# A second, pixels-first copy of x as an input of a two-layer attention and convolution kernel

### What is the reference?

```python
# layer 0
h = gn(x)                                     # 32 groups of 4 channels
q, k, v = split(einsum('bchw,oc->bohw', h, w_qkv))      # 4 heads of 32
k = softmax(k, over the 16384 pixels)
context = einsum('bhdn,bhen->bhde', k, v)
x = x + einsum(w_out, einsum('bhde,bhdn->bhen', context, q)) + b_out
# layer 1
x = x + conv3x3(gn(x), weight)                # padding 1
```

### Which lines change?

x is given to the kernel a second time, laid out by the host as [image, block, 128 pixels, 8 pieces, 1 + 128 channels], with ones in the first column. It is loaded into `xt`, which now has 3 buffers, by one transfer of 516 KB (128 x 1032 x 4 bytes) for each block. The transposes of x in `turn` and their copies in `evict` go, and so does the memset of the ones. The PSUM bank of x's transposes becomes a second bank for those of the exponential. The loads of the ring of x no longer wait for the transposes, but for the key product. The head stage takes 10 blocks in place of 8 (it still transposes x on the tensor engine), and the products of its last blocks are put around the small products of the first group statistics. Some small matrices move into `native_win` to make room.

```diff
+TURNED = 3
-HEAD_BLOCKS = 8
+HEAD_BLOCKS = 10
 def first_step_events():
-    out = [("load_tile", 0), ("load_tile", 1)]
+    out = [("load_turned", 2), ("load_tile", 0), ("load_tile", 1), ("load_turned", 0), ("load_turned", 1)]
...
+        out += [("load_turned", b - 1 + TURNED)] if b else []
         out += [("turn", b, 1), ("evict", b, 1)]
...
 def step_events(q):
-        out += [("split_high", s), ("add_gram", s), ("split_low", s)]
+        out += [("split_high", s), ("add_gram", s), ("split_low", s), ("load_turned", s + TURNED)]
...
-        xt = sb("xt", [128, 2, 2 * SUB, GRAM])
+        xt = sb("xt", [128, TURNED, 2 * SUB, GRAM])
...
-        xt_ps, et_ps = wide_ps[:, 2, :], wide_ps[:, 3, :]
+        et_banks = (wide_ps[:, 2, :], wide_ps[:, 3, :])
...
+            def load_turned(s):
+                if s < 2:
+                    sp.wait_ge(cov_done, 1)
+                elif s >= TURNED:
+                    sp.wait_ge(gram_done, s - TURNED + 1)
+                    if not in_head(*divmod(s - TURNED, BLOCKS)):
+                        sp.wait_ge(part_low_ready, splits(s - TURNED))
+                q, b = divmod(s, BLOCKS)
+                sp.dma_start(xt[:, s % TURNED, :, :], x_turned[q, b]).then_inc(turned_loaded[s % TURNED], 16)
...
                         if at[0] < ALL_BLOCKS:
-                            sp.wait_ge(xt_done, 2 * (at[0] - RING) + 2)
+                            sp.wait_ge(key_done, at[0] - RING + 1)
                             load_block(at[0])
...
             def turn(s, h):
                 n = 2 * s + h
-                if n:
-                    pe.wait_ge(xt_ready, n)
-                for i in range(SUB):
-                    last = pe.transpose(xt_ps[:, i * 128:(i + 1) * 128],
-                                        x_ring[:, s % RING, h * HALF + i * 128:h * HALF + (i + 1) * 128], ident[:, :])
-                last.then_inc(xt_done, 1)
                 pe.wait_ge(exp_ready, s + 1)
-                if n:
-                    pe.wait_ge(et_ready, n)
+                if n >= 2:
+                    pe.wait_ge(et_ready, n - 1)
                 for i in range(SUB):
-                    last = pe.transpose(et_ps[:, i * 128:(i + 1) * 128],
+                    last = pe.transpose(et_banks[h][:, i * 128:(i + 1) * 128],
                                         e_block[:, s % 2, h * HALF + i * 128:h * HALF + (i + 1) * 128], ident[:, :])
                 last.then_inc(et_done, 1)
...
             def evict(s, h):
                 n = 2 * s + h
-                if s < 2:
-                    act.wait_ge(cov_done, 1)
-                else:
+                if s >= 2:
                     act.wait_ge(gram_done, s - 1)
-                    if not in_head(*divmod(s - 2, BLOCKS)):
-                        act.wait_ge(part_low_ready, splits(s - 2))
-                act.wait_ge(xt_done, n + 1)
-                act.activation(xt[:, s % 2, SUB * h:SUB * (h + 1), 1:GRAM], xt_ps.rearrange("n (s c) -> n s c", c=CH),
-                               ACT.Identity).then_inc(xt_ready, 1)
                 act.wait_ge(et_done, n + 1)
-                act.activation(et[:, s % 2, h, :, :], et_ps.rearrange("n (s c) -> n s c", c=CH), ACT.Identity).then_inc(et_ready, 1)
+                act.activation(et[:, s % 2, h, :, :], et_banks[h].rearrange("n (s c) -> n s c", c=CH), ACT.Identity).then_inc(et_ready, 1)
...
+    turned = np.ones((IMAGES, BLOCKS, 128, 2 * SUB, GRAM), np.float32)
+    turned[..., 1:] = x.reshape(IMAGES, CH, BLOCKS, 2 * SUB, 128).transpose(0, 2, 4, 3, 1)
```

More of the change, by code:

```diff
@@ L176, in first_step_events @@
         out += FIRST_TILE.get((0, b), [])
-    out += [("gram", BLOCKS - 1), ("add_gram", BLOCKS - 1), ("split_low", BLOCKS - 1), ("fold", 0, 0), ("pivot", 2)]
+    out += [("gram", BLOCKS - 1), ("add_gram", BLOCKS - 1), ("split_low", BLOCKS - 1),
+            ("load_turned", BLOCKS - 1 + TURNED), ("fold", 0, 0), ("pivot", 2)]
     return out
@@ L267, in step_events, with build @@
     return out
-def build(nc, x, w_key, w_value, w_query, w_out, b_out, w_top, w_middle, w_bottom, identity, group_mean, head_mask, out):
+def build(nc, x, x_turned, w_key, w_value, w_query, w_out, b_out, w_top, w_middle, w_bottom, identity, group_mean, head_mask, out):
     f32, f32r = mybir.dt.float32, mybir.dt.float32r
@@ L303, in build @@
         native_win = sb("native_win", [CH, 2, len(NATIVE_UNITS), QUADS, PADDED])
+        chain_sb, a_full, a_rows, second = (native_win[:, 1, 0, n, 1:1 + CH] for n in range(QUADS))
+        form = native_win[:, 1, 1, 0, 1:1 + CH]
         far_sb = sb("far_sb", [CH, HALF])
@@ L334, in build @@
         mask = sb("mask", [CH, CH])
-        chain_sb = sb("chain_sb", [CH, CH])
-        a_full = sb("a_full", [CH, CH])
-        a_rows = sb("a_rows", [CH, CH])
         a_dev = sb("a_dev", [CH, CH])
-        second = sb("second", [CH, CH])
-        form = sb("form", [CH, CH])
         moments = sb("moments", [CH, 2])
@@ L382, in build @@
         key_ps = wide_ps[:, 0:2, :].rearrange("c h n -> c (h n)")
-        xt_ps, et_ps = wide_ps[:, 2, :], wide_ps[:, 3, :]
-        last_cov_ps = xt_ps[:, 0:2 * CH]
-        head_banks, head_cov_ps = (xt_ps, et_ps), conv_ps[:, 0, 0:CH]
+        et_banks = (wide_ps[:, 2, :], wide_ps[:, 3, :])
+        last_cov_ps = et_banks[0][:, 0:2 * CH]
+        head_banks, head_cov_ps = et_banks, conv_ps[:, 0, 0:CH]
         mat_ps, cov_ps, vec_ps = gram_ps[:, 0:CH], gram_ps[:, 2 * CH:4 * CH], gram_ps[:, 192:192 + 32]
@@ L429, in build @@
         alpha_ready = sem("alpha_ready")
-        xt_done = sem("xt_done")
+        turned_loaded = [sem(f"turned_loaded{n}") for n in range(TURNED)]
         et_done = sem("et_done")
-        xt_ready = sem("xt_ready")
         et_ready = sem("et_ready")
@@ L475, in build @@
         stage_added = [sem(f"stage_added{n}") for n in range(2)]
-        CONSTANTS = 10
+        CONSTANTS = 9
         def rows(ap):
@@ L595, in _ @@
                         if at[0] < ALL_BLOCKS:
-                            sp.wait_ge(xt_done, 2 * (at[0] - RING) + 2)
+                            sp.wait_ge(key_done, at[0] - RING + 1)
                             load_block(at[0])
+                    elif what == "load_turned":
+                        if at[0] < ALL_BLOCKS:
+                            load_turned(at[0])
                     elif what == "load_stat":
@@ L704, in turn @@
                 n = 2 * s + h
-                if n:
-                    pe.wait_ge(xt_ready, n)
+                pe.wait_ge(exp_ready, s + 1)
+                if n >= 2:
+                    pe.wait_ge(et_ready, n - 1)
                 for i in range(SUB):
-                    last = pe.transpose(xt_ps[:, i * 128:(i + 1) * 128],
-                                        x_ring[:, s % RING, h * HALF + i * 128:h * HALF + (i + 1) * 128], ident[:, :])
-                last.then_inc(xt_done, 1)
-                pe.wait_ge(exp_ready, s + 1)
-                if n:
-                    pe.wait_ge(et_ready, n)
-                for i in range(SUB):
-                    last = pe.transpose(et_ps[:, i * 128:(i + 1) * 128],
+                    last = pe.transpose(et_banks[h][:, i * 128:(i + 1) * 128],
                                         e_block[:, s % 2, h * HALF + i * 128:h * HALF + (i + 1) * 128], ident[:, :])
@@ L733, in gram_product @@
                     pe.wait_ge(var_eps_ready, 2)
+                pe.wait_ge(turned_loaded[s % TURNED], 16 * (s // TURNED + 1))
                 for h in range(2):
-                    pe.wait_ge(xt_ready, 2 * s + h + 1)
                     pe.wait_ge(et_ready, 2 * s + h + 1)
                     for i in range(SUB):
-                        last = pe.matmul(gram_ps[:, 0:GRAM], et[:, s % 2, h, i, :], xt[:, s % 2, SUB * h + i, :],
+                        last = pe.matmul(gram_ps[:, 0:GRAM], et[:, s % 2, h, i, :], xt[:, s % TURNED, SUB * h + i, :],
                                          start=(h == 0 and i == 0), stop=(h == 1 and i == SUB - 1))
@@ L752, in moment_product @@
                     moments_ps = last_cov_ps
-                    pe.wait_ge(xt_ready, 2 * ALL_BLOCKS)
+                    pe.wait_ge(et_ready, 2 * ALL_BLOCKS - 1)
                 elif follower == BLOCKS:
@@ L849, in head_turn, with head_moments @@
                     last.then_inc(head_turned, 1)
-            def head_moments(n):
-                pe.wait_ge(head_moved, 2 * n + 2)
-                for i in range(2 * SUB):
+            def head_moments(n, h):
+                pe.wait_ge(head_moved, 2 * n + h + 1)
+                for i in range(SUB * h, SUB * (h + 1)):
                     last = pe.matmul(head_cov_ps, xt[:, n % 2, i, 1:GRAM], xt[:, n % 2, i, 1:GRAM],
                                      start=(n == 0 and i == 0), stop=(n == HEAD_BLOCKS - 1 and i == 2 * SUB - 1))
-                last.then_inc(cov_done if n == HEAD_BLOCKS - 1 else head_summed, 1)
+                if h:
+                    last.then_inc(cov_done if n == HEAD_BLOCKS - 1 else head_summed, 1)
```

(33 more changed lines are left out.)

### Where does the old version spend its time?

The page is one execution under the profiler, slowest core; times in us unless marked ns, Lnnn a source line. Parts: engine busy times, 40 slices in busy tenths (PEclk is TensorE's granted clock), DMA queues, the critical chain, the costliest instruction groups (busy, mean ns, idle before and its releaser), DMA issues.

```text
span 1717.8 us, 27558 instructions
## 1 busy us (share of the span) xinstructions
PE 1686.3 (98%) x9852; PEld 1430.2 (83%) x9852; DVE 1514.1 (88%) x2233; ACT 1256.9 (73%) x2022; POOL 78.8 (5%) x93
## 2 busy tenths in 40 slices
PE   7997999999999999999999999999999999999998
PEld 6776888888888888888888888888888888888765
DVE  6867899999999988998989989999898989988997
ACT  2666777878888788887888878887888667664442
POOL 1000000100000000000000000000000000000000
PEclk9999999999999999999999999999999999999999
DMA  7744477756767657766667758666567555654786
GB/s 301 246 134 140 135 222 231 215 177 229 211 207 219 203 191 235 215 207 191 208 212 224 215 163 251 211 208 210 172 219 214 166 151 180 176 158 146 206 237 167
DMA packets 68724, 343.62 MB, mean 200 GB/s; under 512 B 7664, under 2 KB 12016, under 8 KB 44272
## 3 DMA queue, kind: packets, MB, share of 16 engines
q1 hardware_dynamic: 58944, 275.60, 45.5%
q0 software_dynamic: 9072, 66.06, 19.3%
q10 hardware_dynamic: 576, 0.20, 0.0%
HBM read 207.62 MB, written 133.17 MB: 198 GB/s over the span
## 4 chain that ended last, share of the span: by engine, by line
PE 93%; DVE 5%; issue 1%; DMA 1%; ACT 1%; DVEq 0%; POOL 0%; ACTq 0%; POOLq 0%
PE conv_ps L625 15%; PE conv_ps L627 14%; PE conv_ps L626 14%; PE gram_ps L738 12%; PE gram_ps L766 7%; PE wide_ps L715 6%; PE wide_ps L708 6%; PE wide_ps L625 3%; PE wide_ps L627 3%; PE wide_ps L626 3%; PE conv_ps L680 2%; PE wide_ps L698 2%; PE gram_ps L771 1%; PE conv_ps L642 1%; PE conv_ps L854 1%
## 5 line engine op out<-in xcount | busy, mean ns | idle before, releaser
L625 PE MATMUL conv_ps<-win_hi,wc_hi 128*128 128x512 f32 x1104 | 464.9, 421 | 0.0
L627 PE MATMUL conv_ps<-win_hi,wc_lo 128*128 128x512 f32 x1104 | 441.2, 400 | 0.0
L626 PE MATMUL conv_ps<-win_lo,wc_hi 128*128 128x512 f32 x1104 | 440.7, 399 | 0.0
L910 ACT ACTIVATE xt<-wide_ps 128x512 f32<-128x512 f32 x256 | 152.0, 594 | 209.0 <-PE wide_ps L708 208.0
L738 PEld LDWEIGHTS gram_ps<-xt,et 128*128 128x128 f32 x2048 | 248.3, 192 | 13.2 <-issue 2.9
L738 PE MATMUL gram_ps<-xt,et 128*128 128x129 f32 x2048 | 251.2, 275 | 2.4 <-ACT et L913 2.0
L627 PEld LDWEIGHTS conv_ps<-win_hi,wc_lo 128*128 128x128 f32 x1104 | 208.6, 189 | 53.3
L625 PEld LDWEIGHTS conv_ps<-win_hi,wc_hi 128*128 128x128 f32 x1104 | 208.5, 189 | 42.4 <-issue 1.9
L626 PEld LDWEIGHTS conv_ps<-win_lo,wc_hi 128*128 128x128 f32 x1104 | 208.6, 189 | 42.2 <-issue 1.9
L945 ACT ACTIVATE win_hi<-points 128x1024 fp32r<-128x1024 f32 x184 | 195.7, 1064 | 44.5 <-DVE points L1285 35.0
L1290 DVE TENSOR_TENSOR win_lo<-points,win_hi 128x1024 fp32r<-128x1024 f32 x184 | 223.9, 1217 | 4.1 <-ACT win_hi L945 4.0
(11 more groups left out here) (195 smaller groups left out, 2578.7 us busy)
## 6 DMA issues: line engine op xcount, KB each, us to landing
x_ring<-in_x SPq DMA_DIRECT2D x128, 512.0 KB, 5.0
out<-far_sum SPq DMA_DIRECT2D x63, 1024.0 KB, 4.1
out<-stage POOLq DMA_DIRECT2D x63, 1024.0 KB, 11.8
x_pair<-in_x SPq DMA_DIRECT2D x114, 512.0 KB, 5.5
x_tile<-in_x SPq DMA_DIRECT2D x48, 1152.0 KB, 5.6
x_tile<-in_x SPq DMA_DIRECT2D x16, 1088.0 KB, 5.0
x_tile<-in_x SPq DMA_DIRECT2D x4, 512.0 KB, 12.1
points<-in_x SPq DMA_DIRECT2D x3, 512.0 KB, 9.5
```

Of the source, the lines that this page charges most:

```text
L625: pe.matmul(ps_out, w_hi, m_hi, start=start, stop=False)
L626: pe.matmul(ps_out, w_hi, m_lo, start=False, stop=False)
L627: return pe.matmul(ps_out, w_lo, m_hi, start=False, stop=stop)
L910: act.activation(xt[:, s % 2, SUB * h:SUB * (h + 1), 1:GRAM], xt_ps.rearrange("n (s c) -> n s c", c=CH), ACT.Identity).then_inc(xt_ready, 1)
```

### What were the times without the change?

| | before |
|---|---|
| time of the profiled execution | 1719.56 us |
| span of its profile | 1717.8 us |
| TensorE (PE) busy | 1686.3 us, 98% |
| VectorE (DVE) busy | 1514.1 us, 88% |
| ScalarE (ACT) busy | 1256.9 us, 73% |
| bytes moved by DMA | 343.62 MB, mean 200 GB/s |
| PE on the chain that ended last | 93% |
| of it the transposes of x (L708) | 6% |
| of it the transposes of the exponential (L715) | 6% |

### Faster or slower?

The edit saved 4.9% of the run time.

The changed kernel takes 1635.97 us (median of 4 runs, 1634.44 to 1636.97) against 1720.32 us for the kernel before beside it (4 runs, 1719.11 to 1721.87). The ratio is 0.9508, with a 95% interval of 0.9492 to 0.9525: 84 us or 4.9% faster. Its profiled execution took 1634.44 us, with a span of 1632.6 us.

A forecast was written before the change was run, and what follows sets the result against it. The prediction took TensorE to bound the kernel where the change acts. From 1720 us it took 105 us of departing transposes and added 25 us of new waits: 1640 us, range 1608 to 1685 us.

The forecast's parts named there:

- a gain of 105 us: Whole kernel: about 112 us of transposes of x leave TensorE, less about half of image 0's 14 us.
- 25 us of new waits: TensorE beside a nearly full VectorE in fixed order: 1.5 to 2% of about 1250 us given back, an estimate.
- TensorE bounds the kernel: Stretches amid the images: TensorE busy 199.74 and 199.88 of 200 us; 256 groups of 0.44 us leave, about 112 us.
- ScalarE's 150 us of copies: ScalarE loses 256 copies of x at 0.58 us, about 150 us, and falls further behind; no gain counted.
- VectorE, unchanged in work, would fill up to 97%: Stretches of 200 us shrink to about 186, of which VectorE needs 180 to 182; some 25 us of new waits.
- DMA would cost little: Loads: 128 more of 516 KB, 66 MB, raise the engines' share from 65% to about 80%; little wait expected.
- The prediction's way to the other side: DMA contention: loads and accumulating stores a little over 1 us late in 128 blocks, ending at 1725 us; slower: 0.06.
- Half of image 0's transposes would count: Image 0, TensorE busy 88.97 of 100 us: already idling, so perhaps half of its 14 us counts as gain.
- the head's two further blocks would trade even: Head stage: its two further blocks trade about as much work as they save, so no net term.
- no clock loss to speak of: TensorE in the two stretches amid the images, kernel before: practically no clock loss; no term for it in the sum.

### Why was the prediction right?

It said 1640 us, in a range of 1608 to 1685, from a gain of 105 us less 25 us of new waits; measured are 1636 us. The main cause is what it named: TensorE was full, and the change took 256 groups of four transposes, each 0.44 us from its start to the next group's, out of its stream. With these transposes put back alone, into a bank that nothing copies out, and everything else left as changed, the kernel took 1714.8 us: 79 of the 84 us were gone. Only the loads of x's first copy wait for the transposes again.

- TensorE bounds the kernel, and its transposes of x come out at 0.44 us a group. This held where TensorE was full. The five middle images went from 206.3 to 193.9 us each, 12.4 us less of the 14.1 that their 32 groups cost; the transposes alone, by the run that puts them back, account for 11.3 of it.
- ScalarE's 150 us of copies would bring nothing. They brought next to nothing, and they took less of ScalarE's time than said: its busy time fell by 117 us, as two copies in a row start 0.48 us apart (907.30 and 907.78 us) and not 0.58. In the kernel with the transposes put back ScalarE was at 151 of 200 us, and all of its relief, the second PSUM bank, the longer head and the rest together were worth about 6 us.
- VectorE, unchanged in work, would fill up to 97% and give some gain back. It rose to 191.4 of 200 us (96%) in the middle images and to 99.7 of 100 in image 1. With 0.9 us taken off one of its operations in each block, the changed kernel became 11.5 us faster; the same cut in the kernel before gave 1.2 us. So this mechanism is shown. But the transposes' price was 112 us and the gain 85 us by the profiles, and of the 27 us between them this explains 11, not the 25 that were put down to it.
- DMA would cost little. With seven eighths of the new loads left out the kernel was 3.8 us faster (the intervals overlap a little), 3 us of it in the first two images; the five middle images took 969.35 us against 969.33. The prediction's way to the other side had a slip in its sum: for contention to use up the gain, 85 us over 128 blocks, 0.66 us in each block would have been enough, not "a little over 1 us".
- Half of image 0's transposes would count, 7 us, and the head's two further blocks would trade even. This term was too small. Up to the third block of image 1 the transposes' price is 16.7 us (38 groups), and the gain was 3.6 us by the profiles of the two kernels and 6.6 us between the changed kernel and the one with the transposes put back; so 10 to 13 us stayed behind. A marker this early is good to some 3 us only (164.7 and 167.6 us in two profiles of kernels that are all but alike up to there). With 8 head blocks again the kernel took 1638.9 us, 3 us more, so that part of even this gain may be the longer head's; the intervals overlap.

So the mechanism was right, and that the forecast came within 4 us is in part luck: it held back 7 us for image 0 and 25 us for new waits, 32 in all, where 27 stayed behind, and the one term was too small by 3 to 6 us while the other was too large by some 14. Image 0's 13 us and VectorE's 11 leave some 3 us whose cause is open.

Why image 0 gave so little is read from the traces. It has no convolution beside it, and a block is a serial chain: key product, running maximum, exponential, while the next key product waits for the exponential, which reads the same PSUM banks. The prediction took TensorE to idle in image 0, from the 88.97 us of 100 between 100 and 200 us. Between 40 and 100 us it did not: it was nearly full before the change. What the change did there is in these lines: the stretch from 40 to 100 us, and TensorE's wait for the exponential ahead of a key product between 36 and 160 us (total, times, longest), the kernel before first in each pair.

```profile
40.00:100.00 60.00, 57.46 (x386) 45.68 (x385) 45.45 (x84) 37.81 (x66) 0.00 (x0) 1.00 0.72 223
40.00:100.00 60.00, 50.74 (x291) 36.04 (x290) 44.36 (x84) 26.77 (x44) 0.00 (x0) 0.97 0.91 316
```

```profile
PE wide_ps L698 <- ACT e_block L893: 2.5, 3, 1.7
PE wide_ps L714 <- ACT e_block L909: 9.3, 7, 1.8
```

Seven blocks of it, from key product to key product at about 49 us, took 5.49 us each before (49.19 to 87.62 us), 5.71 us after (49.30 to 89.27 us), 5.86 us after with the transposes put back (50.14 to 91.15 us), and 5.44 us with seven eighths of the new loads left out (49.37 to 87.45 us). So TensorE's own work in a block and the chain beside it had been almost equally long. When 0.88 us of transposes left a block, TensorE waited for the exponential in their place, and the traffic of the new loads added 0.27 us a block. The chain need not be that long: the changed kernel has blocks of 4.6 us too (66.87 to 71.48 us), where VectorE takes the maximum right behind the key product. This is its timeline in the block after, several engines, the wait before an operation in brackets:

```profile
71.48 1.98 PE L714 MATMUL wide_ps<-x_ring,wk_now 128*128 128x512 f32 x4
...
73.72 1.29 DVE L1058 BATCH_NORM_STATS2 x_stats<-x_pair 128x6 f32<-128x512 f32 x2 [0.39 <-DMA x_pair<-in_x]
...
74.93 1.27 DVE L1139 TENSOR_SCALAR_CACHE_REDUCE e_block<-wide_ps,neg_max 128x1024 f32<-128x1024 f32 x1
...
76.24 1.11 ACT L909 ACTIVATE e_block<-wide_ps,neg_max 128x1024 f32<-128x1024 f32 x1 [1.65 <-DVE e_block L1139]
...
77.40 1.98 PE L714 MATMUL wide_ps<-x_ring,wk_now 128*128 128x512 f32 x4 [1.28 <-ACT e_block L909]
```

The key product is over at about 73.4 us, but VectorE, in its fixed order, first waits for the load of the next image's statistics and takes them, and starts the maximum at 74.93. The exponential ends at 77.35, and TensorE, idle for 1.28 us, starts the next key product at 77.40. That another order on VectorE would let the gain out in image 0 was not tried.

Another part of what stayed behind was not in the prediction at all: the clock of TensorE. The prediction read "no clock loss to speak of" from the kernel before and had no term for it in the changed one. In the changed kernel the granted clock falls for a few microseconds behind the chain of small products, in five images between 200 us and the end of the transposes; in the kernel before it did so in two. Of the other kernels, those without the transposes of x have three (VectorE relieved), four (8 head blocks) and five (loads left out) such falls, those with the transposes one (put back) and two (the kernel before with VectorE relieved). Windows of the changed kernel, TensorE alone: window, length, busy, clock, DMA share and GB/s.

```profile
944.00:946.00 2.00, 1.72 (x10) 1.00 0.00 0
946.00:948.00 2.00, 2.00 (x19) 0.97 0.21 27
948.00:950.00 2.00, 2.00 (x9) 0.50 0.62 237
950.00:952.00 2.00, 2.00 (x9) 0.67 0.69 66
952.00:954.00 2.00, 2.00 (x12) 1.00 0.69 139
```

A clock of 0.50 is the level of 1.2 GHz in place of 2.4. A pair of 128 x 256 products and the pair after it start 0.85 us apart here and 0.44 us apart in the kernel before (998.68 and 999.12 us). These are the timelines' lines, the changed kernel's first:

```profile
948.51 1.06 PE L658 MATMUL conv_ps<-base,a_dev 128*128 128x256 f32 x2
949.36 0.63 PE L659 MATMUL conv_ps<-wc_made,a_dev 128*128 128x128 f32 x2
```

```profile
998.68 0.60 PE L642 MATMUL conv_ps<-base,a_dev 128*128 128x256 f32 x2
999.12 0.38 PE L643 MATMUL conv_ps<-wc_made,a_dev 128*128 128x128 f32 x2
```

Summed over windows of 5 us as length times one minus the clock, from the third block of image 1 to the end of the transposes, the shortfall is 6.8 us before, 12.0 us after, and 6.8 us with VectorE relieved; TensorE's idle time there is 3.7, 9.6 and 6.6 us. So the change's 11.1 us of idle time and lost clock shrink to 2.9 us when VectorE has room, which suggests that part of VectorE's price is paid as clock. It is not shown: a fall costs 1.7 us and one more or less in a profile may be chance (the kernel with 8 head blocks, with VectorE as full as in the changed one, has a shortfall of 8.5 us), and that a fall follows from VectorE's waits was not tested by itself. From 40 us to the third block of image 1 the same sum rose from 1.9 to 6.8 us, and TensorE's idle time from 11.9 to 19.4 us: together 12 us, which is nearly all of the 13 us that are missing there by these two profiles. The clock's share of it is uncertain: the kernel before with VectorE relieved has 6.7 us of shortfall in that stretch as well.

The Trainium skill's page "TensorE: Matmul & The Clock Gate" tells, in its section "A second HAM failure mode: psum-queue depth-cycling", of a kernel where TensorE pauses briefly between groups of matmuls so often that its clock swings between the two levels. This trace agrees in so far as the fall to 0.50 came without a long pause: between 938 and 948 us TensorE has two idle pieces, of 0.17 and 0.28 us. It does not show a swing from group to group: there is one fall in an image at most, here behind 18 matmuls of a single column (945.74 to 947.7 us), and which of the two, the pauses or these small matmuls, brings it on, no run here tells.

### What carries over to other kernels?

Price what leaves a full engine by the distance of starts, not by the durations (0.44 us a group here, against 0.60 us of busy time), then look at the second engine: work taken from a 99.9% full one comes out at only 12.4 of 14.1 us when the next one is 90% full. And look stage by stage for a serial chain beside the engine that seems full. In image 0 TensorE was 96% busy, and yet blocks got hardly shorter when 0.88 us of its work left each of them, because the chain over VectorE and ScalarE was as long.

### What was not expected of the hardware?

TensorE's clock fell to half for a few microseconds in five images after the change, and in two before it, though the engine was busy 199.2 of 200 us in the stretches around. The loss is only some 1.7 us each time, but the lost clock grew by 5 us of the 11 us that idle time and clock together took from image 1 on. And DMA engines at a share of 0.82 to 0.84, with 265 to 269 GB/s moved, delayed nothing in the middle images: leaving out 58 MB of loads changed them by 0.02 us in 969.
